# Second layer of a two-layer transformer block: own tiles attended one after the other, in blocks of 64 queries, with the first tile's feed-forward between the quads

### What does this kernel compute?

```python
# layer 0: sliding-window attention (32 query heads, 8 key heads of 128), then a gated feed-forward
# layer 1:
q, k, v = split(x @ w_attn + b_attn)                       # 32 heads of 16
scores = einsum('bqhd,bkhd->bhqk', q, k) / 16
rel = pos[None, :] - pos[:, None]
scores = where(rel <= 0, scores + slopes[:, None, None] * rel, -inf)
x = layernorm(x + softmax(scores) @ v @ w_proj + b_proj)   # heads joined again
x1, x2 = split(x @ w12.T + b12)
x = layernorm(x + (silu(x1) * x2) @ w3.T + b3)
```

### What was edited?

A unit now holds two heads for 64 queries, on its 128 rows. Block t (0 to 3) of 64 own queries sees (t + 1) x 128 keys. The first four quads hold blocks 0 and 1 (the first own tile) of one group each, side by side, 384 columns. Quads 4, 6, 8, 10 hold block 2 of a group and quads 5, 7, 9, 11 block 3 (the second own tile). The two heads' results come out of 32-column value products, as a block diagonal that the normalisation picks by a product with a mask and a sum. The scores of heads of a pair share one slope, the ratio being in the table of distances.

Keys of tokens 256 to 511 are projected in quads 2 and 3; queries 2 and 3 stay in quads 0 and 1. In quads 6, 8, 9 and 10 stand the first tile's projection, its transposes, and the two halves of its up projection. These, and the queries and keys, use transpose bank T[0], and the quad's third unit waits until it has been read. The first tile's down projection stands behind the last quad. The last layernorm is done for each tile by itself.

```diff
-        def heads_of(u):
-            quad, r = divmod(u, 4)
-            c, kind = divmod(quad, 3)
-            H = c * HPC + 2 * r
-            if kind == 0:
-                return [(H + e, 0, slice(e * XK, (e + 1) * XK)) for e in range(2)]
-            return [(H + kind - 1, 1, slice(0, YK))]
+        def scored(n):
+            return (n, (0, 1)) if n < CH else ((n - CH) // 2, (2 + (n - CH) % 2,))
+        def parts_of(u):
+            return [(t, slice(P if t == 1 else 0, (P if t == 1 else 0) + (t + 1) * P)) for t in scored(u // 4)[1]]
...
@@ pe: before the quads @@
             l1_keys(2, 0)
             l1_keys(3, 0)
-            l1_keys(0, 1)
-            l1_keys(1, 1)
             l1_queries(0)
-            l1_keys(2, 1)
-            l1_keys(3, 1)
-            l1_scores(0)
             l1_queries(1)
             l1_values(2)
+            l1_scores(0)
             l1_values(3)
             for n in range(QUADS):
...
@@ pe: a quad @@
+                if n < 4 or n in (6, 8, 9, 10):
+                    if n > 0:
+                        l1_pv(n - 1, 0)
+                    pe.wait_ge(s1_pT[0], 2 * n + 1)
+                    if n < 2:
+                        l1_queries(n + 2)
+                    elif n < 4:
+                        l1_keys(2 * n - 4, 1)
+                        l1_keys(2 * n - 3, 1)
+                    elif n == 6:
+                        l1_proj(0, range(CH))
+                    elif n == 8:
+                        own_transposes(0)
+                    else:
+                        own_up(0, n - 9)
+                    if n > 0:
+                        l1_pv(n - 1, 1)
+                    l1_transposes(4 * n + 3)
...
+                    if n < 2:
+                        pe.wait_ge(s1_qraw, n + 3)
+                    elif n < 4:
+                        pe.wait_ge(s1_k, 2 * n + 2)
+                    elif n == 6:
+                        pe.wait_ge(s1_added, 1)
+                    elif n == 8:
+                        pe.wait_ge(s2_xT, 2)
+                    else:
+                        pe.wait_ge(s2_add, n - 8)
+                    l1_transposes(4 * n + 2)
...
@@ pe: behind the quads @@
-            l1_proj(0, range(CH))
-            l1_pv(QUADS - 1)
-            l1_recip_transposes(CH - 1, 1)
-            l1_proj(1, range(CH - 1))
-            own_transposes(0)
-            l1_proj(1, (CH - 1,))
-            own_up(0, 0)
-            own_up(0, 1, (0,))
-            own_transposes(1)
-            own_up(0, 1, (1,))
-            own_up(1, 0)
             own_gated_transposes(0, 0)
             own_gated_transposes(0, 1)
+            l1_proj(1, range(CH - 1))
+            l1_pv(QUADS - 1)
+            own_down(0, range(2))
+            l1_proj(1, (CH - 1,))
+            own_down(0, range(2, HC))
+            own_transposes(1)
+            own_up(1, 0)
             own_up(1, 1)
-            own_down(0, range(2))
             own_gated_transposes(1, 0)
-            own_down(0, range(2, HC))
+            own_down(1, range(2))
             own_gated_transposes(1, 1)
-            own_down(1, range(HC))
+            own_down(1, range(2, HC))
...
@@ dve @@
+            def l1_normalise(k):
...
+                link(nc.vector.tensor_tensor(recipT, O[k % 2][:, 0:OWN], recipT, ALU.mult))
+                heads = recipT.rearrange("p (t e s) -> p t e s", t=2, e=2)
+                nc.vector.tensor_tensor(out1T.rearrange("p (t s) -> p t s", t=2), heads[:, :, 0, :], heads[:, :, 1, :],
+                                        ALU.add).then_inc(s1_out, 1)
...
             for n in range(QUADS):
...
+                if n < 4:
+                    l1_pT(4 * n + 1)
+                elif n == 7:
+                    ln_rsqrt(4, (1,))
+                elif n > 9:
+                    own_gate(0, n - 10)
...
+                if n == 6:
+                    l1_residual(0)
+                elif n in (9, 10):
+                    own_add(0, n - 9)
+                if n in (4, 5, 7, 11):
+                    l1_pT(4 * n + 2)
+                    if n < 11:
+                        l1_pT(4 * n + 3)
+                else:
+                    l1_pT(4 * n + 3)
+                    if n < 4:
+                        l1_pT(4 * n + 2)
```

More of the change, by code:

```diff
@@ L29 @@
 OWN = SEQ // SHARE
[L30 to L31 removed]
+QT = OWN // TT
 LAYERS = 2
@@ L208, in build @@
         s1_s = sem("l1_scores_full")
-        s1_zero = sem("l1_value_gaps_zeroed")
         s1_masked = sem("l1_scores_masked")
         s1_exp = sem("l1_exp_done")
-        s1_t = sem("l1_transposes_full")
+        s1_t = [sem(f"l1_transposes_full{i}") for i in range(2)]
         s1_pT = [sem(f"l1_pT_copied{i}") for i in range(2)]
@@ L494, in _ @@
             split("proj1")
-            pool.wait_ge(s1_vproj, TT)
[L497 to L516, removed]
+            def split_quarter(name, i, q):
+                key, part, src = split_parts(name, i)
+                if q == 0:
+                    pool.wait_ge(s_stage[i], 16 * stage_no(name, i) + 16)
+                last = split_part(key, slice(part.start + 512 * q, part.start + 512 * (q + 1)), src[:, 512 * q:512 * (q + 1)])
+                if q == 1:
+                    last.then_inc(s_split[i], 1)
@@ new lines, in l1_recip_rows @@
+            def l1_recip_rows(k):
+                c, t0 = k % CH, k // CH * 2
+                pool.wait_ge(s1_recip, k + 1)
+                after(pool, s1_rowsT, k)
+                src = recips1[:, c, t0:t0 + 2, :].rearrange("p t r -> p (t r)").unsqueeze(2)
+                nc.gpsimd.tensor_tensor(recip_rows.rearrange("p (r d) -> p r d", d=PR),
+                                        src.to_broadcast([P, 2 * PAIRS, PR]),
+                                        own_head_t.unsqueeze(1).to_broadcast([P, 2 * PAIRS, PR]),
+                                        ALU.mult).then_inc(s1_rows, 1)
@@ new lines, in _ @@
+            pool.wait_ge(s1_vproj, TT)
+            split_quarter("up1b", 0, 0)
+            l1_recip_rows(0)
+            split_quarter("up1b", 0, 1)
+            split_quarter("up1b", 1, 0)
+            l1_recip_rows(1)
+            split_quarter("up1b", 1, 1)
+            l1_aT(0)
+            l1_recip_rows(2)
+            l1_aT(1)
+            l1_recip_rows(3)
+            pool.wait_ge(s1_kproj, 2 * CH)
+            split_quarter("down1", 0, 0)
+            l1_aT(2)
+            split_quarter("down1", 0, 1)
@@ L518, in three @@
+            split_quarter("down1", 1, 0)
+            l1_aT(3)
+            l1_recip_rows(4)
+            split_quarter("down1", 1, 1)
+            l1_aT(4)
+            l1_recip_rows(5)
+            final_bias(0)
+            l1_aT(5)
+            l1_recip_rows(6)
+            l1_recip_rows(7)
+            l1_aT(6)
+            final_bias(1)
         def three(out_ap, ah, al, bh, bl, first=True, last=True, skip=False):
@@ L846, in l1_values @@
                         xT_chunk(2)(c)
-                    last = three(bank[V_BANK[t]][:, :], xT_h[:, c, t * P:(t + 1) * P], xT_l[:, c, t * P:(t + 1) * P],
+                    last = three(V_BANK[t][:, :], xT_h[:, c, t * P:(t + 1) * P], xT_l[:, c, t * P:(t + 1) * P],
                                  w_h["o1"][:, c * 512:(c + 1) * 512], w_l["o1"][:, c * 512:(c + 1) * 512],
@@ L852, in l1_keys @@
             def l1_keys(c, half):
[L854 to L864, removed]
+                if half == c == 0:
+                    weights_ready("key1")
+                tokens, cols = slice(half * 256, half * 256 + 256), slice(c % 2 * 256, c % 2 * 256 + 256)
+                project(K_BANK[half][c // 2][:, cols], "key1", 512, c * P, lambda part, k: part[:, k, tokens]) \
+                    .then_inc(s1_kproj, 1)
             def l1_queries(c):
@@ L899, in l1_transposes @@
                 after(pe, s1_pT[u % 2], u // 2)
-                if u < 2:
-                    pe.wait_ge(s1_qraw, u + 1)
-                for j in range(4):
+                for j in range(tiles_of(u)):
                     last = nc.tensor.transpose(T[u % 2][:, j * P:(j + 1) * P],
                                                probs_ring[u % RING][:, j * P:(j + 1) * P], ident_t[:, :])
-                last.then_inc(s1_t, 1)
-            def l1_pv(n):
-                c, kind = divmod(n, 3)
-                for i in range(2):
[L911 to L931, removed]
-                                                skip_group_check=True)
-                last.then_inc(s1_pv, 1)
@@ L935, in l1_recip_transposes, with l1_pv @@
-            def l1_recip_transposes(c, i):
-                pe.wait_ge(s1_rows, out_no(c, i) + 1)
-                for t in range(2) if c < CH - 1 else (i,):
-                    last = nc.tensor.transpose(O[c % 2][:, OWN + t * P:OWN + (t + 1) * P],
-                                               recip_rows[:, t, :, :].rearrange("p h d -> p (h d)"), ident_t[:, :])
+                last.then_inc(s1_t[u % 2], 1)
+            def l1_pv(n, part=None):
+                (c, tiles), k = scored(n), out_of(n)
+                if part != 1:
```

(132 more changed lines are left out.)

341 lines of the change are left out of this document (162 added, 179 removed).

### Where does the old version spend its time?

How to read it: one execution, slowest core, us unless ns; L and a number is a source line. 1 busy time by engine, 2 the same in 40 slices (tenths; PEclk the granted TensorE clock), 3 DMA queues, 4 the chain that set the end, 5 groups by cost and what they waited for, 6 DMA issues and landing times.

```text
span 520.0 us, 9755 instructions; the slowest of 8 cores (514.9 to 520.0 us)
## 1 busy us (share of the span) xinstructions
PE 492.6 (95%) x3372; PEld 426.5 (82%) x3372; DVE 420.9 (81%) x879; ACT 298.1 (57%) x803; POOL 334.5 (64%) x490
## 2 busy tenths in 40 slices
PE   7999899999999999999999999999999997998893
PEld 6888788888888988888888888888998986776672
DVE  3678978988989988987987987859978458998676
ACT  3467656656756766757656766631311457999210
POOL 0667989999898984982961970998766829310000
PEclk9999989999999999999999999999999989999998
DMA  7247132322223221221220220133032313100001
GB/s 177 81 117 225 23 112 89 101 83 70 93 62 102 82 84 38 82 81 43 82 81 2 82 77 6 60 104 103 5 137 71 113 42 85 40 1 3 1 1 40
DMA packets 13008, 37.46 MB, mean 72 GB/s; under 512 B 1824, under 2 KB 2080, under 8 KB 12832
## 3 DMA queue, kind: packets, MB, share of 16 engines
q1 hardware_dynamic: 12960, 36.85, 22.8%
HBM read 36.32 MB, written 0.52 MB: 71 GB/s over the span
## 4 chain that ended last, share of the span: by engine, by line
PE 77%; DVE 11%; ACT 6%; issue 3%; DMA 2%; SPq 0%; DVEq 0%; ACTq 0%
PE bank L520 23%; PE bank L522 22%; PE bank L521 22%; ACT probs L1271 3%; PE bank L686 3%; DMA probs<-in_xT 2%; PE bank L903 1%; PE bank L889 1%; ACT work L1091 1%; DVE newton L1632 1%; PE bank L694 1%; DVE stats L1607 1%; DVE probs L1704 1%; ACT ring L1271 1%; DVE xn L1644 1%
## 5 line engine op out<-in xcount | busy, mean ns | idle before, releaser
L426 POOL CAST wq_h<-stage 128x256 fp32r<-128x256 f32 x92 | 50.2, 546 | 61.4 <-PE bank L522 49.7
L428 POOL TENSOR_TENSOR wo_l<-stage,wo_h 128x256 fp32r<-128x256 f32 x96 | 84.4, 879 | 7.7
L428 POOL TENSOR_TENSOR wq_l<-stage,wq_h 128x256 fp32r<-128x256 f32 x92 | 76.7, 833 | 7.4
L1091 ACT ACTIVATE work<-bank 64x512 f32<-64x512 f32 (+3 forms) x105 | 60.6, 580 | 30.6 <-PE bank L522 19.2
L520 PE MATMUL bank<-xT_h,wq_h 128*128 128x512 f32 (+1 forms) x200 | 72.8, 364 | 1.1 <-DVE work L1443 1.1
L522 PE MATMUL bank<-xT_h,wq_l 128*128 128x512 f32 (+1 forms) x200 | 71.2, 356 | 0.0
L521 PE MATMUL bank<-xT_l,wq_h 128*128 128x512 f32 (+1 forms) x200 | 71.0, 355 | 0.0
L426 POOL CAST wo_h<-stage 128x256 fp32r<-128x256 f32 x96 | 57.2, 596 | 11.6 <-PE bank L522 8.9
L520 PE MATMUL bank<-wo_h,aT_h 128*128 128x512 f32 x152 | 61.0, 401 | 1.8 <-DVE aT_l L1418 1.3
L521 PE MATMUL bank<-wo_l,aT_h 128*128 128x512 f32 x152 | 59.6, 392 | 0.0
L522 PE MATMUL bank<-wo_h,aT_l 128*128 128x512 f32 x152 | 59.6, 392 | 0.0
(11 more groups left out here) (165 smaller groups left out, 1433.7 us busy)
## 6 DMA issues: line engine op xcount, KB each, us to landing
stage<-in_w_o SPq DMA_DIRECT2D x16, 512.0 KB, 3.6
stage<-in_w_q SPq DMA_DIRECT2D x14, 512.0 KB, 3.6
stage<-in_w_kv SPq DMA_DIRECT2D x16, 256.0 KB, 2.7
stage<-in_w_down SPq DMA_DIRECT2D x4, 512.0 KB, 3.5
probs<-in_xT SPq DMA_DIRECT2D x4, 256.0 KB, 5.1
stage<-in_w_q SPq DMA_DIRECT2D x4, 256.0 KB, 8.6
xn<-in_x SPq DMA_DIRECT2D x1, 1024.0 KB, 11.5
stage<-in_w_up0a SPq DMA_DIRECT2D x2, 512.0 KB, 3.5
```

Source lines behind the costliest of these rows:

```text
L426: nc.gpsimd.tensor_copy(w_h[key][:, piece], raw).then_inc(s_high, 1)
L428: last = nc.gpsimd.tensor_tensor(w_l[key][:, piece], raw, word(w_h[key][:, piece]), ALU.subtract)
L1091: return nc.scalar.activation(dst, src, ACT.Copy)
```

### How fast was the old version?

| | before |
|---|---|
| time, median of 3 runs | 520.44 us (520.25 to 520.6) |
| span of the profiled execution, slowest core | 520.0 us (cores 514.9 to 520.0) |
| busy, of the span | PE 95%, PEld 82%, DVE 81%, POOL 64%, ACT 57% |
| mean granted TensorE clock, cores | 0.985 to 0.997 |
| chain that ended last | PE 77%, DVE 11%, ACT 6%, issue 3%, DMA 2% |

### Faster or slower?

The edit cost 2.8% of the run time.

| | before | after |
|---|---|---|
| time, median | 520.52 us (520.25 to 520.79) | 535.81 us (535.16 to 535.83) |
| ratio after / before | | 1.0283, 95% interval 1.0244 to 1.0322 |
| span of the profiled execution, slowest core | 520.0 us | 533.4 us (cores 526.8 to 533.4) |
| mean granted TensorE clock, cores | 0.985 to 0.997 | 0.972 to 0.987 |
| last transposes of the last quad end | 483.86 us | 500.03 us |

The changed kernel is 2.8% slower. One of its four executions, at 580.11 us, ran at a clearly lower clock on the cores of a die, as did three of the later executions; the ranges, ratios and intervals are without them, the medians with them.

A forecast was written before the change was run, and what follows sets the result against it. PE, DVE and ACT together were taken to bound the loop, then a dependent chain. Last transposes stay near 484 us, the 36 us behind become about 31; lower clock costs 1, fuller start gives 1: 515 us, range 508 to 522.

The forecast's parts named there:

- Three engines bound the loop together: Second layer's quads, 450 to 460 us: PE busy 9.34, DVE 9.90, ACT 9.39 of 10 us; a dependent chain binds afterwards.
- 4 us more were forecast: DVE: 10 us of masks and copies leave; first tile's steps 8 us, normalisations 4 us and key rounding 2 us come.
- the forecast's terms make about 6 us more: PE in the loop: 8.7 us less attention, 36 moved matmuls add 8.3 us, 48 key matmuls add some 6 us.
- The last transposes were expected at 484 us: End of the loop: last transposes about where they were, the loop starting sooner by the moved key matmuls, some 6 us.
- The masks and copies get cheaper: DVE in the loop: 64 masks go from 35.2 to 30.9 us, transposed copies from 19.1 to about 13.4 us.
- A sixth less attention pays for the moved work: Loop: 40 tiles of 128 keys instead of 48 per group; PE loses 8.7 us and gains 8.3 us of matmuls.
- The gain is behind the quads: After the last transposes: the first tile's work leaves the tail, so 36 us become about 31 us.
- forecast 7 us: From last transposes to second residual: 7 us instead of 9.4 us, for projection, last value product and normalisation.
- forecast 16 us: Second to last residual, before 18.75 us: 4.6 to the transposes, 1.6 xT, 5.5 for 24 matmuls, 4.4 gating and down projection.
- The forecast had allowed 1 us for it: Behind the loop: PE idles during the layernorm, so a lower clock may take 1 us back.
- The strongest way to the other side: Eight quads lending a transpose bank lose a microsecond each, with 4 us of DVE work uncovered: 526 us; slower had 0.14.

### Why was the prediction wrong?

The prediction was 515 us, 508 to 522 us, with 0.80 for faster. The kernel took 535.8 us against 520.5 us. **The main cause: the first tile's projection and feed-forward, set between the second tile's quads, cost 16.7 us there and saved 4.5 us behind the quads.** The attention runs in twelve quads of four units each: scores on PE, masks on DVE, exponentials on ACT, transposes and value products on PE. With these steps alone put back behind the quads the kernel took 523.7 us, 12.1 us less: quads 4 to 11 fell from 48.3 to 31.6 us, and what follows them grew from 33.4 to 37.9 us. Of the 16.7 us, 8.3 us are the matmuls themselves, for which PE had no room (busy for 28.8 of 31.6 us without them). About 2 us more are time in which PE was busy for longer than that. Another 5.0 us are waits of PE, most of them for masks and for a transpose bank that the moved steps borrow, and 1.3 us are the lower clock, by a core of the changed kernel whose clock stayed at 1.00 and that took 47.0 us for the same quads. The keys in quads 2 and 3 cost another 3.4 us, measured alone, and with both put back the kernel took 520.0 us, as before: the small blocks by themselves paid for nothing.

Step by step:

- *Three engines bound the loop together; so its length follows from the sum of their work.* **This is the step that failed.** It was read from a stretch of the kernel before, where DVE was busy for 9.90 of 10 us, and carried over to a loop with another order. On DVE the sum was right in total: 4 us more were forecast, and its busy time from the first scores to the last transposes went from 55.4 to 59.4 us. On PE it was short: the forecast's terms make about 6 us more (8.7 us less attention, 8.3 us of moved matmuls, 6 us of keys), and PE's busy time in the same stretch went from 60.4 to 73.3 us, in part at a lower clock (mean 0.90 instead of 0.97). And the stretch went from 68 to 89 us, with DVE idle for 30 us of it, so no sum of one engine's work gives its length. The last transposes were expected at 484 us and ended at 500.03 us, and these 16 us are more than the whole loss of the profiled execution, 13.4 us.
- *Where the time went instead.* A transpose bank was lent to the projections and transposes put between the quads. On DVE, which takes its list in order, the step that empties this bank stood between a quad's second and third mask. It waits for PE's projection and ACT's copy, 3.03 us in quad 2, and the masks behind it, whose scores lay ready, wait too; the next scores wait for the masks. PE lost 11.1 us in eight such waits. With nothing changed but the masks set ahead of that step, the waits for masks fell to 1.7 us and the kernel to 528.4 us, 7.4 us less. So half of the loss was the order on one engine. Most of that lies where the queries and keys stand: quads 0 to 3 fell from 35.7 to 29.2 us on the slowest core (medians of eight cores 35.2 and 31.1 us), quads 4 to 11 from 48.3 to 45.9 us.
- *The masks and copies get cheaper, 284 ns at 128 columns and 550 ns at 384.* Right: 278 and 542 ns, and DVE's masks and copies together were busy for 42.1 us, forecast 44.3 us.
- *A sixth less attention pays for the moved work.* Only in half of the loop. With nothing between quads 4 to 11, these took 31.6 us instead of 36.1 us: 4.5 us of the 8.7 us that a sixth of the whole loop was put at, and all that can be asked of these quads, which have an eighth fewer columns. Quads 0 to 3 have a quarter fewer, and there nothing came: with the small blocks and only queries 2 and 3 between the quads they took 27.1 us instead of 21.6 us, quads 0 and 1 alone 18.6 us instead of 11.2 us at a mean clock of 0.82. As quad 0 opened 5.1 us sooner, quad 4 opened about when it did before; what follows the quads took 1.8 us longer, and the kernel took 520.0 us. With the masks ahead of the queries' rounding there it was 0.5% faster than before (0.9948 of it, interval 0.9924 to 0.9971), so the blocks do save a little.
- *The gain is behind the quads: 31 us instead of 36 us.* Right in kind, half in size: 33.4 us, 2.7 us gained. To the second residual it took 6.4 us, forecast 7 us. From there to the last residual it took 20.0 us, forecast 16 us. PE has little to do through the layernorm, and the granted clock was 0.61 from 511 to 519 us: the first half of the up projection took 5.3 us (512.29 to 517.57 us) where 12 matmuls of 0.23 us make 2.8 us. The forecast had allowed 1 us for it. The last tile's chain also shares DVE with the first tile's last layernorm.
- *The strongest way to the other side: eight quads lend a bank and wait for DVE, 526 us.* The place was right, the mechanism half: PE waited little for the lent bank itself (0.57 us in quad 2; 1.5 us in three waits over all quads), and DVE was not full but idle, for 30 of 89 us. It was put at a microsecond for each quad; quads 0 to 3 took 8 to 10 us each and quads 6 to 9 took 6.6 to 8.0 us, where the plain ones, 4 and 5, took 4.0 and 4.8 us and the matmuls put into one make at most 3 us. It had been given the smaller chance, and its price was far too low.

The clock is part of it and not the cause. On the slowest core it was at 0.66 to 0.67 in two stretches of 10 us. With only the masks set first it still was 0.70 in the second, and 7.4 us were gone. A core of the changed kernel with a mean clock of 0.987 still took 527.8 us, where the slowest core before, at 0.985, took 520.0 us. In the second stretch groups of matmuls took up to twice as long: twelve score matmuls of 512 columns took 0.98 us in quad 6 and 1.65 us there, and quad 8 as a whole 8.0 us, where it took 6.7 us on the core whose clock stayed at 1.00. The Trainium skill, "TensorE: Matmul & The Clock Gate", section "Wait — 56ns, not 53.3ns?", gives 426.7 ns from start to start of 512-column matmuls at 1.2 GHz and 215.7 ns at 2.4 GHz. The trace agrees at the lower level, with 0.43 us from one to the next behind the last layernorm, and is some 6% above the page at the upper one, with 0.23 us elsewhere.

Not settled: how much of the 5.0 us of waits a better order could give back. Setting the masks first gave 2.5 us in quads 4 to 11, and the first tile's layernorm on DVE then held up two copies and with them PE for 1.8 us. Nor is it shown by a run of its own what the 2 us are by which PE was busy longer than the moved matmuls; four short transposes moved too, and the quads' own groups of matmuls were split around the moved ones. Last, with the small blocks, all keys and queries projected ahead of the quads and no bank lent, quads 0 and 1 still took 14.5 us, against 11.2 us before with two groups of queries among them: the trace shows PE waiting 2.6 us for ACT's copy of the queries and then 1.4 us, and a clock of 0.66 behind it, but no run took these away.

### What carries over to other kernels?

An engine at 99% in one stretch bounds that order of the work, not the next one: before adding up busy times for a software pipeline, put each new step into every engine's list and see which ready instruction comes to stand behind a step that waits for two other engines. As far as this case shows, work is worth moving off a tail only into a stretch where PE has that much idle time, and with the pipeline's own instructions first on the engines that drain it. Count what it frees at the tail (here 4.5 us) before what it fills (8.3 us).

### What was not expected of the hardware?

- The granted clock fell in the quads, not only behind them: 0.66 in 470 to 480 us, in which PE had waited 2.66 us for masks. On core 5 the same wait of 2.66 us, before the same scores, was followed by a clock of 1.00. The scores on the slowest core, with the wait ahead of them, of the kernel after:

```profile
474.32 0.80 PE L932 MATMUL bank<-k_hl,v_hl 32*128 32x512 f32 x4 [2.66 <-DVE negmax L1763]
474.88 0.66 PE L932 MATMUL bank<-q_hl,v_hl 32*128 32x512 f32 x4
475.31 0.66 PE L932 MATMUL bank<-k_hl,aT_hl 32*128 32x512 f32 x4
475.90 1.54 PE L944 MATMUL bank<-ident_t,probs 128*128 128x128 f32 x6
```

  Six transposes took 1.54 us; in quad 3, at 1.00, six took 0.85 us.
- A shorter mask is not cheaper in proportion: 278 ns for 128 columns, 416 ns for 256, 542 ns for 384 and 687 ns for 512. A quarter of the columns costs 40% of the time. A sixth fewer columns made the masks 12% cheaper by mean times count (35.2 to 30.9 us), and 7% by their busy time (32.0 to 29.9 us).
